# Gated cross-attention with a mixture of experts: heads divided before their transpose, and the router's logits turned and woven between the down products

### Which function is being tuned?

```python
def xattn(x, cond, ...):                 # B=8, N=512 queries, M=1601 context rows, D=512, 16 heads of 32
    q = _qdq(x) @ _qdq(wq).T + bq        # _qdq: int8 fake quantisation of each row
    k, v = split(cond @ wkv.T + bkv, 2)
    attn = softmax(einsum('bnhd,bmhd->bhnm', q, k) / sqrt(32))
    o = einsum('bhnm,bmhd->bnhd', attn, v).reshape(B, N, C)
    return _qdq(o) @ _qdq(wp).T + bp

def ffn(x, ...):                         # E=32 experts, 4 of them for each token, CAP=128 slots for each expert
    scores = sigmoid(x @ gate_w.T)
    topk_idx = top 4 of scores + gate_bias, within the 2 best of 4 groups
    out = moe(x, topk_idx, topk_w, w1, w2, w3)
    shared = silu(x @ shared_gate) * (x @ shared_up) @ shared_down
    return out + shared

x = x + tanh(g_xattn) * xattn(layernorm(x), ctx)
x = x + tanh(g_ffn) * ffn(layernorm(x))
```

### What was edited?

- Heads: VectorE takes the reciprocal of the whole `sum_ps` (128x512) and multiplies the copied heads by it before the transpose. The transposes of the sums (`sumT`) and ScalarE's copy of the sums go; after the transpose one copy moves the heads to `work`.
- Logits: the gate's weights are the stationary side (32 columns), the tokens the moving side (128 columns), in four strips of one bank. For batches 1 to 7 the four chunks stand behind the hidden transposes and down tiles 0, 1 and 2. ScalarE copies the result, and one transpose turns it, behind down tile 3.
- Routing of a batch moves from between the additions of the shared result to the front of that batch's gate chunks, and the counts (`cum`, `total`) and slots to after the third of four chunks.
- In the very last group TensorE sums 6 steps in place of 3, so GpSimd adds 7 in place of 10.
- V tiles of the next batch begin in step 2 of the fourth group, not 3. The normalisation of the next x, and the deviations of h, come one step later.

```diff
 SBANKS, NBANKS, HALVES = 2, 4, 3
-POOL_STEPS = [kt for kt in range(KT) if kt not in (4, 8, KT - 1)]
-FIRST_SUMS = 4
+PE_SUMS, LAST_PE_SUMS = (4, 8, KT - 1), (2, 4, 6, 8, 10, KT - 1)
+BIAS_STEP = 4
 MAX_STEPS = range(3, KT - 1)
...
 O_SCALE, O_ROUND, O_CLIP, O_INT, O_TURN, Y_AT = 3, (4, 5), (5, 6), (7, 8), 9, 10
-H_STATS, H_STD, H_RSTD, H_NORM, LATE_HEADS = 0, 1, 2, (3, 4), 10
+H_STATS, H_STD, H_RSTD, H_NORM, LATE_HEADS = 0, 2, 3, (4, 5), 10
 HALF_TILES = (range(TT // 2), range(TT // 2, TT))
-FIRST_X = 1
+FIRST_X, NEXT_X = 1, 1
 UN = 4
...
+def pe_sums(n):
+    return PE_SUMS if n + 1 < B * GROUPS else LAST_PE_SUMS
+def pool_steps(n):
+    return [kt for kt in range(KT) if kt not in pe_sums(n)]
+def added_after(n):
+    return sum(len(pool_steps(m)) for m in range(n))
...
-    return (s // KT) * len(POOL_STEPS) + POOL_STEPS.index(s % KT)
+    return added_after(s // KT) + pool_steps(s // KT).index(s % KT)
...
 def head_tiles(b, g):
-    return [("oT", b, g), ("sumT", b, g)]
+    return [("oT", b, g)]
...
     if g == GROUPS - 1 and b + 1 < B:
-        tiles += [("v", b + 1, t) for t in range(V_AHEAD) if t + 3 == kt]
+        tiles += [("v", b + 1, t) for t in range(V_AHEAD) if t + 2 == kt]
     return tiles
...
     gates = gate_tiles(f)
-    order = gates[0:4] + [("cum", f), ("total", f)] + gates[4:]
+    order = gates[0:6] + [("cum", f), ("total", f)] + gates[6:]
     if f == 0:
...
     if f + 1 < B:
-        order += [("hT", f + 1, c) for c in range(DC)] + down[0:1] + [("logits", f + 1)]
-        down = down[1:]
+        order += [("hT", f + 1, c) for c in range(DC)] + down[0:1] + [("logitsT", f + 1)]
+        down = down[1:] + [("logits", f + 1)]
     return order + down
...
+            def logits_chunk(ps, f, c):
+                wait_read(pe, "hT", f, c)
+                for t in range(TT):
+                    last = nc.tensor.matmul(ps[t * E:(t + 1) * E, 0:P], gateT[:, c, :], hT[:, c, t * P:(t + 1) * P],
+                                            start=(c == 0), stop=(c == DC - 1))
+                return last
...
                 elif kind == "oT":
-                    pe.wait_ge(heads_copied, group(b, key[2]) + 1)
+                    pe.wait_ge(heads_divided, group(b, key[2]) + 1)
                     ps = open_tile(*key)
...
                         last = nc.tensor.transpose(ps[:, t * P:(t + 1) * P], oT_sb[:, t * P:(t + 1) * P], ident[:, :])
-                elif kind == "sumT":
-                    pe.wait_ge(sums_copied, group(b, key[2]) + 1)
-                    ps = open_tile(*key)
-                    for t in range(TT):
-                        last = nc.tensor.matmul(ps[:, t * GH:(t + 1) * GH], sum_sb[:, t * P:(t + 1) * P],
-                                                ident[:, ::DH], start=True, stop=True)
                 elif kind == "oiT":
...
                         last = nc.tensor.transpose(ps[:, t * P:(t + 1) * P], h_in[b % 2][:, t, c * P:(c + 1) * P], ident[:, :])
+                elif kind == "logitsT":
+                    ps = open_tile(*key)
+                    for c in range(DC):
+                        last = logits_chunk(ps, b, c)
                 elif kind == "logits":
-                    for c in range(DC):
-                        wait_read(pe, "hT", b, c)
+                    wait_read(pe, "logitsT", b)
                     ps = open_tile(*key)
-                    for t in range(TT):
-                        for c in range(DC):
-                            last = nc.tensor.matmul(ps[:, t * E:(t + 1) * E], hT[:, c, t * P:(t + 1) * P], gateT[:, c, :],
-                                                    start=(c == 0), stop=(c == DC - 1))
+                    last = nc.tensor.transpose(ps[:, 0:TT * E], logits_sb[:, :], ident[:, :])
                 elif kind in ("gate", "up"):
...
                 w, slot = rows(kt), s % HALVES
-                if kt == FIRST_SUMS and s >= KT:
-                    pe.wait_ge(sums_copied, s // KT)
+                first = kt == pe_sums(s // KT)[0]
+                if first and s >= KT:
+                    pe.wait_ge(sums_inverted, s // KT)
                 for j in range(GH):
                     last = nc.tensor.matmul(sum_ps[j * DH:(j + 1) * DH, :], ones[0:w, :], probs[0:w, slot, j, :],
-                                            start=(kt == FIRST_SUMS), stop=False)
+                                            start=first, stop=False)
                 last.then_inc(probs_used, 1)
...
-                pe.wait_ge(probs_added, (n + 1) * len(POOL_STEPS) * GH)
+                pe.wait_ge(probs_added, added_after(n + 1) * GH)
                 for j in range(GH):
...
                         heads_of(s - 1)
-                if kt and (kt - 1) not in POOL_STEPS:
+                if kt and (kt - 1) not in pool_steps(s // KT):
                     sums_of(s - 1)
...
             accumulated_sums(B * GROUPS - 1)
-            for key in head_tiles(B - 1, GROUPS - 1) + [("hT", 0, c) for c in range(DC)] + [("logits", 0)]:
+            for key in head_tiles(B - 1, GROUPS - 1) + [("hT", 0, c) for c in range(DC)] + [("logitsT", 0), ("logits", 0)]:
                 tile(key)
...
                 for key in ffn_tiles(f):
+                    if key == ("logitsT", f + 1):
+                        logits_ps = open_tile(*key)
+                        logits_chunk(logits_ps, f + 1, 0)
+                        continue
                     tile(key)
+                    if f + 1 < B and key[0] == "down" and key[2] == 1:
+                        logits_chunk(logits_ps, f + 1, 1)
+                    if f + 1 < B and key[0] == "down" and key[2] == 2:
+                        logits_chunk(logits_ps, f + 1, 2)
+                        close(logits_chunk(logits_ps, f + 1, 3), "logitsT", f + 1)
...
                     nc.scalar.copy(hT[:, key[2], :], ps[:, :]).then_inc(free_of(*key), 1)
+                elif kind == "logitsT":
+                    ps = full(act, *key)
+                    nc.scalar.copy(logits_sb[:, :], ps[:, 0:P]).then_inc(free_of(*key), 1)
                 elif kind == "logits":
...
                 act.wait_ge(probs_used, (n + 1) * KT)
+                if n:
+                    act.wait_ge(bank_full[ring.last_bank("oT", (n - 1) // GROUPS, (n - 1) % GROUPS)],
+                                ring.done("oT", (n - 1) // GROUPS, (n - 1) % GROUPS))
                 nc.scalar.copy(oT_sb[:, :], o_ps[:, :]).then_inc(heads_copied, 1)
-            def copy_sums(n):
-                act.wait_ge(acc_summed, n + 1)
-                nc.scalar.copy(sum_sb[:, :], sum_ps[:, :]).then_inc(sums_copied, 1)
...
                     exp_of(s, j)
-                    if j == 1 and g == 2 and b + 1 < B and kt == X_STD:
+                    if j == 1 and g == 2 and b + 1 < B and kt == X_STD + NEXT_X:
                         deviations(x_var_ready, b + 2, x_std_ready)
...
                         tile(key)
-                if kt == 0 and s:
-                    copy_sums(s // KT - 1)
                 if g == 2 and b + 1 < B:
-                    x_part(b + 1, kt)
+                    x_part(b + 1, kt - NEXT_X)
                 if g == 0 and b:
...
             copy_heads(B * GROUPS - 1)
-            copy_sums(B * GROUPS - 1)
-            for key in [("hT", 0, c) for c in range(DC)] + [("logits", 0)]:
+            for key in [("hT", 0, c) for c in range(DC)] + [("logitsT", 0), ("logits", 0)]:
                 tile(key)
...
                     tile(key)
-                    if key == ("logits", 1):
+                    if key == ("logitsT", 1):
                         deviations(h_var_ready, B, h_std_ready)
...
                         V.reduce_max(row_max[:, :], piece_max[:, :, :], X_AXIS).then_inc(row_max_ready, 1)
-                elif kind == "sumT":
+                elif kind == "oT":
                     heads_out(b, key[2])
...
                 po = full(dve, "oT", b, g)
-                pss = full(dve, "sumT", b, g)
-                V.reciprocal(rsum[:, :, :].rearrange("p t j -> p (t j)"), pss[:, 0:TT * GH]
-                             ).then_inc(free_of("sumT", b, g), 1)
-                wait_read(dve, "sumT", b, g)
-                for t in range(TT):
-                    last = V.tensor_tensor(
-                        work[:, t, g * P:(g + 1) * P].rearrange("p (j d) -> p j d", j=GH),
-                        po[:, t * P:(t + 1) * P].rearrange("p (j d) -> p j d", j=GH),
-                        rsum[:, t, :].unsqueeze(2).to_broadcast([P, GH, DH]), ALU.mult)
-                    if t < TT - 1:
-                        step.mark(last)
-                last.then_inc(free_of("oT", b, g), 1)
+                V.tensor_copy(work[:, :, g * P:(g + 1) * P], po[:, :].rearrange("p (t n) -> p t n", t=TT)
+                              ).then_inc(free_of("oT", b, g), 1)
                 wait_read(dve, "oT", b, g)
+            def divide_heads(n):
+                dve.wait_ge(acc_summed, n + 1)
+                V.reciprocal(sum_sb[:, :], sum_ps[:, :]).then_inc(sums_inverted, 1)
```

(36 more changed lines are left out.)

### What does the profiler show before the change?

How to read it: one execution, slowest core, us unless ns; L and a number is a source line. 1 busy time by engine, 2 the same in 40 slices (tenths; PEclk the granted TensorE clock), 3 DMA queues, 4 the chain that set the end, 5 groups by cost and what they waited for, 6 DMA issues and landing times. The chain is left out here.

```text
span 3145.8 us, 43433 instructions
## 1 busy us (share of the span) xinstructions
PE 2824.6 (90%) x14876; PEld 1215.4 (39%) x14876; DVE 1791.0 (57%) x3878; ACT 1383.7 (44%) x2460; POOL 1808.2 (57%) x1570
## 2 busy tenths in 40 slices
PE   5898999899989988999899899989998799998987
PEld 3333333333333333333333333333332354444766
DVE  6576567756675666667557756775664343433222
ACT  4155446644564456456545644564456210000111
POOL 0285567656656676667566656765668423223455
PEclk9798999999999999999999999999999899899999
DMA  4111012101211031103111201221011123131996
GB/s 126 39 45 52 24 35 72 54 22 35 77 53 39 18 94 47 35 22 95 30 35 58 66 23 35 72 54 33 23 53 57 68 99 110 61 121 55 310 282 116
DMA packets 146586, 215.59 MB, mean 69 GB/s; under 512 B 24984, under 2 KB 78232, under 8 KB 146368
## 3 DMA queue, kind: packets, MB, share of 16 engines
q1 hardware_dynamic: 130496, 195.95, 20.7%
q0 software_dynamic: 15872, 16.87, 2.9%
HBM read 126.49 MB, written 34.24 MB: 51 GB/s over the span
## 5 line engine op out<-in xcount | busy, mean ns | idle before, releaser
L1549 POOL TENSOR_TENSOR prob_acc<-prob_acc,probs 128x512 f32<-128x512 f32 x1152 | 1430.7, 1279 | 420.6 <-ACT probs L1065 420.6
L1065 ACT ACTIVATE probs<-s_ps 128x512 f32<-128x512 f32 (+1 forms) x1664 | 937.2, 596 | 770.0 <-PE s_ps L841 738.8
L1286 DVE TENSOR_REDUCE piece_max<-r_all 128x1 f32<-128x400 f32 (+1 forms) x2048 | 1027.7, 565 | 142.1 <-PE r_all L763 135.3
L763 PE MATMUL r_all<-k_flat,q_stack 96*128 96x400 f16 (+1 forms) x2048 | 604.7, 352 | 110.2 <-DVE piece_max L1286 41.4
L841 PE MATMUL s_ps<-q_stack,k_flat 97*128 97x512 f16 (+1 forms) x1664 | 631.1, 396 | 60.7 <-ACT probs L1065 52.5
L855 PE MATMUL o_ps<-probs,v_sb 128*32 128x512 f32 (+1 forms) x3328 | 465.3, 632 | 21.6 <-ACT probs L1065 21.6
L841 PEld LDWEIGHTS s_ps<-q_stack,k_flat 97*128 97x128 f16 (+1 forms) x1664 | 160.1, 101 | 630.5 <-ACT probs L1065 424.5
L1546 POOL COPY prob_acc<-probs 128x512 f32<-128x512 f32 x128 | 73.0, 616 | 494.1 <-PE sum_ps L875 359.5
L763 PEld LDWEIGHTS r_all<-k_flat,q_stack 96*128 96x128 f16 x2048 | 203.7, 100 | 387.7 <-DVE piece_max L1286 125.8
L1581 POOL DMA_INDIRECT slot_rows<-payload,slot x128 | 125.7, 982 | 300.1 <-DVE slot L1462 230.7
L1280 DVE SCALAR_TENSOR_TENSOR k_lo<-r_all,bk_col,k_hi 128x400 f16<-128x400 f32 (+1 forms) x128 | 81.7, 638 | 280.7 <-ACT k_hi L1023 280.7
(11 more groups left out here) (220 smaller groups left out, 2832.3 us busy)
## 6 DMA issues: line engine op xcount, KB each, us to landing
k_flat<-k_hi SPq DMA_DIRECT2D x256, 100.1 KB, 2.2
ctx_raw<-in_ctx SPq DMA_DIRECT2D x96, 256.0 KB, 2.8
xin<-in_x SPq DMA_DIRECT2D x16, 1024.0 KB, 5.6
k_flat<-k_lo SPq DMA_DIRECT2D x128, 100.1 KB, 2.2
v_sb<-in_L_ffn_w SPq DMA_DIRECT2D x18, 512.0 KB
q_stack<-q_hi SPq DMA_DIRECT2D x256, 32.0 KB, 1.8
h_rows<-work SPq DMA_DIRECT2D x8, 1024.0 KB, 4.5
x_rows<-xin SPq DMA_DIRECT2D x8, 1024.0 KB, 6.8
```

The lines of the kernel that those rows point to most:

```text
L763: last = nc.tensor.matmul(ps[:, 0:w], q_stack[0:KSPLIT, g % 2, j, qt * P:(qt + 1) * P], k_stack[0:KSPLIT, g % 2, j, at:at + w], start=True ...
L1065: nc.scalar.activation(probs[0:w, slot, j, :], s_ps[j % SBANKS][0:w, :], ACT.Exp).then_inc(probs_ready, 1)
L1286: V.reduce_max(piece_max[:, j * TT + qt, i:i + 1], ps[:, 0:PIECE[i]], X_AXIS).then_inc(free_of(*key), 1)
L1549: last = G.tensor_tensor(prob_acc[:, j, :], prob_acc[:, j, :], probs[:, slot, j, :], ALU.add)
```

### How fast was the old version?

| what | value |
|---|---|
| time, median of 3 runs | 3150.37 us (3142.95 to 3155.71) |
| profiled execution | 3147.53 us, span 3145.8 us |
| TensorE matmul busy | 2824.6 us, 90% |
| VectorE busy | 1791.0 us, 57% |
| ScalarE busy | 1383.7 us, 44% |
| GpSimd busy | 1808.2 us, 57% |
| granted TensorE clock, mean | 0.947 |

### Did it help?

New time over old: 0.983, so faster.

The changed kernel takes 3096.97 us (median of 4 runs, 3092.07 to 3099.64) against 3150.33 us for the kernel before (median of 4 runs): ratio 0.983, 95% interval 0.9807 to 0.9854, so 53 us less. The profiled execution has a span of 3095.3 us where it had 3145.8 us.

The account below looks back on a forecast made before the run. TensorE, busy for 90% of the span, was taken to bound the kernel wherever the change acts. Terms: 38 + 18 + 8 + 6 - 3 - 10 - 7 = 50 us, so 3100 us, between 3070 and 3130.

Parts of the forecast that it names:

- the logits' term: Shared feed-forward part, between two down tiles: 7.5 us before, 5.5 us to gain in each of 7 batches, 38 us.
- Dividing the heads first: Attention: vanished transposes of the sums gain 18 us, ScalarE's vanished copy 8 us; later key residues cost 10 us.
- The reciprocal's cost: VectorE's reciprocal grows to about 3.1 us: 3 us open wait at the end of attention, 10 us for later key residues.
- the strongest way to the slower side: Attention: reciprocal and multiply delay key residues and maxima 4 us in 31 groups, 124 us, ending at 3204 us; slower: 0.05.
- The last group: End of attention: GpSimd has 12 adds fewer, which removes its 6.29 us wait; counted as 6 us gained.
- The later slots: Start of the experts: last batch's slots ready one chunk later, lengthening TensorE's 6.96 us wait for gathered rows; 7 us lost.

### Why was the prediction right, and where its terms were not?

The prediction was 3100 us (3070 to 3130) and the kernel took 3097 us. The direction and the main cause were right, but the closeness is partly luck: several terms missed, one effect was not in it at all, and the errors cancelled.

**Main cause, right: the router's logits leave TensorE's path.** Put alone on the kernel before, turning and weaving them (with the routing moved to suit) took 3150 us to 3124.5 us, ratio 0.9909 (0.988 to 0.9939), about half of the gain of 53 us. The old form loaded 128 columns of weights for every 32 columns moved and held TensorE for 5.55 us in one batch; the new one takes about 1.4 us (0.35, 0.35 and some 0.6 us for the chunks, 0.1 us up to the next product for the transpose). The four strips of 32 run side by side: eight such records of 512 columns took 1.06 us, eight full-width ones 3.60 us, so 3.4 times faster. The Trainium skill, page "TensorE: Matmul & The Clock Gate", section "Part 3: Packing small matmuls — row/col tiling", states that such tiles run concurrently and gives 2.38 times for three column tiles. The trace agrees in kind, with four tiles here.

**What the prediction left out: the old logits cost TensorE its clock.** In each of the seven batches with logits in the shared feed-forward part, the granted clock of the kernel before fell from 2.4 to 1.2 GHz (share 1.00 to 0.50) 1.6 to 4.9 us after their first record, and stayed there for 3.4 to 10.2 us. Until it fell, TensorE had moved 32 columns for each load of weights, with stalls between. The down products behind the logits then ran at half speed. These are eight records of one before the logits and, in the windows below, the first four behind them (kernel before), and then the whole feed-forward stretch, from the first gate product to the last down product, in the kernel before (from 2468.49) and the changed one (from 2439.87):

```profile
2565.96 3.60 PE L828 MATMUL r_all<-k_flat,probs 128*128 128x512 f32 x8
2577.09 3.57 PE L828 MATMUL r_all<-k_flat,probs 128*128 128x512 f32 x4 [0.63 <-issue]
core 0: us, PE busy (x) PEld busy (x) DVE busy (x) ACT busy (x) POOL busy (x), PEclk, DMA share, GB/s
2565.96:2569.56 3.60, 3.60 (x10) 1.34 (x8) 0.00 (x0) 0.59 (x1) 2.80 (x3) 1.00 0.02 1
2577.09:2580.66 3.57, 3.57 (x5) 1.51 (x5) 2.37 (x27) 0.28 (x1) 0.00 (x0) 0.50 0.00 0
2468.49:2902.70 434.21, 406.15 (x1249) 202.75 (x1249) 171.63 (x717) 50.36 (x87) 128.87 (x142) 0.92 0.24 81
2439.87:2846.60 406.73, 376.50 (x1254) 168.70 (x1255) 172.99 (x717) 51.29 (x95) 124.57 (x138) 0.98 0.26 86
```

Of the stretch 70 us lay at the lower clock before and 14 us after, so at most 28 us came back by it. The matmul records at the lower clock took 29 us longer in all than as many of their kind at the full one before, and 7 us after: by this estimate some 22 us of the stretch's 27.5 us are clock. Kernels with the same code there bear it out: the stretch took 404.2 us in the one with 10.2 us at the lower clock and 413.7 us in the one with 27.3 us. With the logits part put alone on the kernel before, 26 of the 70 us at the lower clock were left. What in the logits makes the clock fall was not tested.

**The size of the logits' term failed: 38 us predicted, 27.5 us measured for the shared feed-forward part.** The subtraction slipped first: 1.1 and 0.5 us off 7.5 us leave 5.9 us, which is 41 us in seven batches, not 5.5 and 38. Then the whole gap of 7.5 us between two down products was charged to the instructions in it, though 1.34 + 0.63 us of it were stalls that the profile calls "issue". These did not go with the logits: over the whole span they were 18.6 us on the logits and the down products before and 20.7 us after, now mostly in front of down products. And part of the 5.55 us was the lower clock; in the next batch 28 of the 32 records took 3.59 us, nearly all at the full one. At the full clock the new form therefore saves some 2.2 us a batch, 15 us in seven, and the clock brings the 22 us above. About 10 us of that were lost again: TensorE's waits in the stretch grew by 3 us, and the down products at the full clock took 0.465 us a record in place of 0.436, 7 us in all. The first batch even got worse, from 19.8 to 26.3 us between its first and last down product, with a stall of 3.80 us and a wait of 3.18 us for VectorE in it, while the six behind it gained 4.7 us each. What makes the "issue" stalls was not tested.

**Dividing the heads first: 18 us for the vanished transposes and 8 us for ScalarE's copy, less 10 us for later key residues, so 16 us predicted; 7 to 11 us measured.** Two kernels that differ by this part, and by the deviations of h one step later, took 3124.5 and 3113.6 us. In the traces 7.3 us of it lie in 30 attention groups; the rest lies mostly in the feed-forward stretch, where both have the same code but 26.1 and 10.2 us at the lower clock. The change takes 31.3 us of TensorE's work and a ScalarE copy from each group, but groups have steps in which TensorE waits for exponentials, maxima or stacked keys anyway. Busy time saved was worth a third of itself or less.

**The reciprocal's cost failed, to the good side.** Its length was well read: 3.1 us predicted from the 16-element and 4-element forms, 3.36 us measured. But 13 us were charged for it, and no cost shows: with a plain copy of 0.69 us in its place the kernel took 3097.07 us against 3096.97 us, with runs of each that lie up to 10 us apart. In the groups it lies in time in which VectorE waited for key tiles: its idle time ahead of the key residues fell from 280.7 to 108.4 us. At the end of attention TensorE does wait 4.25 us for it, but the first gate product waits for the shared weights behind that: it came 13.2 us after the last accumulated sums began, and 13.8 us without the reciprocal. So the strongest way to the slower side, 124 us for maxima held back by this reciprocal, had no ground. The first batch's logits, 4.62 us before and 1.17 us now, gained nothing there for the same reason.

**The V tile in step 2: counted as nothing, worth 14 us beside the rest of the change.** With V tiles back in step 3 the kernel took 3111.1 us. The prediction looked at TensorE's load, which moves from one step to another without changing. It missed that step 2 lies ahead of an open wait: the score pieces of step 3 wait for the stacked keys' DMA, 31.1 us in all with V in step 3 and 18.2 us with V in step 2.

**The later x normalisation: counted as nothing, costs 13 us.** With it back in its old steps the kernel took 3083.9 us, ratio 0.9788 (0.9745 to 0.9831), so this line of the change is a loss. The third groups are 11 to 13 us longer with it in both pairs of kernels that differ by it. It puts a clip and two integer copies into the last steps, where VectorE's maxima and TensorE's score pieces already take turns. With it a clip took 1087 ns on average and without it 698 ns, and TensorE waited 55.1 us for maxima in place of 43.2 us, 18.2 us for stacked keys in place of 8.5 us and 10.6 us for context rows in place of 0.3 us, but 22 us less for exponentials. The loss is shown; the way from the clip to these waits is argued only.

**The last group: 6 us predicted, 8.6 us in the trace.** GpSimd adds 7 steps in place of 10, its 6.29 us wait is gone, and the stretch went from 52.8 to 44.2 us. It was not tried alone.

**The later slots: 7 us predicted, 5.4 us measured.** The wait for the first gathered rows went from 6.96 to 12.38 us. It can't simply be had back: with the slots one chunk earlier the wait was 4.31 us, but TensorE waited 15.6 us for VectorE in the gate and up products, and the kernel took 3095.0 us.

How the errors met, by the stretches of the two traces: the feed-forward part brought 10.5 us less than said. The attention groups up to the last brought 19.8 us in place of 16: some 7 us from the heads, 9 us from the V tile and the x shift together (24.7 us less 15.5 us), which both counted as nothing, and 4 us that also appear with the logits alone, so scatter. The last group and the stretch behind it brought 8.8 us in place of 3, and the slots cost 1.6 us less. So 10.5 us too much stand against some 11 us too little, and the 3 us between 3100 and 3097 say nothing about any single term.

### What carries over to other kernels?

Before work is moved, ask of the place it goes to what TensorE waits for there: a tile in front of a DMA wait was worth 14 us though the work stayed the same, and a normalisation moved into crowded steps cost 13 us. Before calling a gap the price of the instructions in it, subtract stalls that belong to no one (here "issue") and look at the granted clock, in the gap and behind it: here eight records of the down products took 3.60 us in front of the logits, and four took 3.57 us behind them. At the joint of two stages find the load that the second one starts with: what is saved ahead of it is lost again where that load is issued behind it.

### What did the runs show of the hardware?

VectorE's reciprocal of 128x512 elements took 3358 ns, a copy of the same tile 692 ns. From 250 ns at 16 elements to 3358 ns at 512 it is 6.3 ns an element. TensorE's fp32 records of 128x512 took 0.43 us each at a granted clock of 1.00 and 0.85 us at 0.50.

The Trainium skill, page "VectorE: DVE Perf Modes", section "Walkthrough: the 8-slice pipeline in each mode", describes the reciprocal as an iterative divide with a repeat count of 8. By that page's clock of 0.96 GHz, 6.3 ns is an estimated 6 cycles an element. The trace agrees that the operation is slow, at 4.9 times the copy; its slope is nearer 6 cycles than 8.
